# Router logits from the transposed residual in a fused attention and mixture-of-experts kernel

### What is the reference?

```python
x = x + tanh(g_xattn) * attention(layernorm(x), ctx)        # the residual, x1 in the kernel
h = layernorm(x)                                            # y in the kernel
scores  = sigmoid(h @ w_gate.T)                             # the router's logits, 16 experts
# the best two of four groups by the sum of their two best scores, then the best four experts
weights = chosen scores / (their sum + 1e-6)
g = silu(einsum('th,efh->tef', h, w1_e))
u = einsum('th,efh->tef', h, w3_e)
routed = einsum('tef,ehf,te->th', g * u, w2_e, combine)     # combine holds the weights
out = x + tanh(g_ffn) * (routed + shared(h))
```

### Which lines change?

The logits no longer come from y. TensorE turns x1 apart (`turn_x1`), multiplies it in float32 with a gate matrix whose mean over the features is taken out (`center_gate`, one matmul with `minus_center`, so the sign is turned too), and ScalarE multiplies by the reciprocal deviation when it reads the logits; in the first half it takes the exponential in the same instruction. Before, a logit was three products of rounded parts of y and the gate. `turn_y` now turns y alone. The calls move: the first half's router parts 0 and 1 run within the attention of the last batch, parts 2 and 3 after it; `attend(3)`, `residual(3)` and `norm_y(3)` come ahead of the second step's `up` or right behind the first step; the second half's logits come after two spreads at step 2, and the parts of its router at steps 3, 3, 4 and 5 in place of 5, 5, 7 and 7. In the diff, lines that only declare semaphores are left out.

```diff
@@ -128,12 +127,12 @@
         yT_hi = sb("yT_hi", [P, TOKENS], F32R)
         yT_lo = sb("yT_lo", [P, TOKENS], F32R)
         wg = sb("wg", [P, EXPERTS])
-        wg_hi = sb("wg_hi", [P, EXPERTS], F32R)
-        wg_lo = sb("wg_lo", [P, EXPERTS], F32R)
+        minus_center = sb("minus_center", [P, P])
+        wg_mid = sb("wg_mid", [P, EXPERTS])
...
@@ -473,23 +475,30 @@
                     act.wait_ge(s_attn, j)
                 nc.scalar.copy(oT[:, :], ps_o[:, 0:SEQ]).then_inc(s_oT, 1)
 
+            def move_x1(j):
+                act.wait_ge(s_x1T, j + 1)
+                nc.scalar.copy(x1T[:, SEQ * j:SEQ * (j + 1)], ps_m[:, SEQ:2 * SEQ]).then_inc(s_x1T_sb, 1)
+
             def move_y(j):
-                a = SEQ * j
                 act.wait_ge(s_yT, j + 1)
-                nc.scalar.copy(yT_hi[:, a:a + SEQ], ps_m[:, 0:SEQ]).then_inc(s_yTact, 1)
-                nc.scalar.copy(x1T[:, a:a + SEQ], ps_m[:, SEQ:2 * SEQ]).then_inc(s_yTact, 1)
-
-            def move_logits(j):
+                nc.scalar.copy(yT_hi[:, SEQ * j:SEQ * (j + 1)], ps_m[:, 0:SEQ]).then_inc(s_yThi, 1)
+
+            def scale_logits(j):
+
                 act.wait_ge(s_logit, j + 1)
-                nc.scalar.copy(logit_sb[:, QT * j:QT * j + QT, :].rearrange("p a b -> p (a b)"),
-                               ps_m[:, 0:QT * EXPERTS]).then_inc(s_logit_sb, 1)
-
-            def exp_logits(h):
-                act.wait_ge(s_logit_sb, QT * (h + 1))
-                if h >= 1:
-                    act.wait_ge(s_comb, h)
-                nc.scalar.activation(expneg[:], logit_sb[:, HTILES * h:HTILES * (h + 1), :], ACT.Exp,
-                                     scale=-1.0).then_inc(s_expneg, 1)
+                act.wait_ge(s_rstd2, j + 1)
+                early_half = j < BATCHES // HALVES
+                for qt in range(QT):
+                    t = QT * j + qt
+                    nc.scalar.activation((expneg if early_half else logit_sb)[:, t % HTILES, :],
+                                         ps_m[:, qt * EXPERTS:(qt + 1) * EXPERTS],
+                                         ACT.Exp if early_half else ACT.Copy,
+                                         scale=rstd2[:, t:t + 1]).then_inc(s_logit_sb, 1)
+
+            def exp_logits():
+                act.wait_ge(s_logit_sb, TILES)
+                act.wait_ge(s_comb, 1)
+                nc.scalar.activation(expneg[:], logit_sb[:], ACT.Exp).then_inc(s_expneg, 1)
 
             cT_high(0, 0)
             act.wait_ge(s_wqk, 1)
@@ -533,12 +542,14 @@
                         act.wait_ge(s_tg, 1)
                         nc.scalar.activation(wv_sb[:, :], wv_sb[:, :], ACT.Copy,
                                              scale=tgates[:, 0:1]).then_inc(s_wvg, 1)
+                    if b >= 2 and qt == 1:
+                        move_x1(b - 2)
                     for g in before:
                         move_pair(g)
                     if b == 1 and qt == 1:
                         move_x(2)
-                    if b == 3 and qt == 0:
-                        move_logits(0)
+                    if b >= 2 and qt == 1:
+                        scale_logits(b - 2)
                     for g in after[:1]:
                         move_pair(g)
                     if b == 1 and qt == 1:
@@ -557,28 +568,28 @@
 
             first = PAIRS * (BATCHES - 1)
             move_pair(first)
-            move_logits(1)
             move_pair(first + 1)
-            exp_logits(0)
             move_o(2)
             silu_of(0)
             move_pair(first + 3)
             silu_of(1)
+            move_x1(2)
             move_pair(first + 4)
+            scale_logits(2)
+            z_high(0)
             move_y(2)
-            z_high(0)
-            move_logits(2)
             move_o(3)
             move_comb(0)
             for i in range(2, STEPS):
                 if i == TURN_Y3:
                     move_y(3)
                 silu_of(i)
-                if i == LOGITS3:
+                if i == 2:
+                    move_x1(3)
 
                     nc.scalar.activation(scrap[:, :], tgates[:, 0:1], ACT.Exp)
-                    move_logits(3)
-                    exp_logits(1)
+                    scale_logits(3)
+                    exp_logits()
                 if i - 1 < STEPS - END_STEPS:
                     z_high(i - 1)
                 if i == FT:
@@ -692,7 +703,7 @@
 
             def yT_low(j):
                 a = SEQ * j
-                dve.wait_ge(s_yTact, 2 * (j + 1))
+                dve.wait_ge(s_yThi, j + 1)
                 nc.vector.tensor_tensor(yT_lo[:, a:a + SEQ], ps_m[:, 0:SEQ], yT_hi[:, a:a + SEQ].bitcast(F32),
                                         ALU.subtract).then_inc(s_yTlo, 1)
 
@@ -714,7 +725,10 @@
             def router(h, part):
                 if part == 0:
 
-                    dve.wait_ge(s_expneg, h + 1)
+                    if h == 0:
+                        dve.wait_ge(s_logit_sb, HTILES)
+                    else:
+                        dve.wait_ge(s_expneg, 1)
                     route(nc.vector.tensor_scalar(r_den[:], expneg[:], 1.0, None, ALU.add))
                     route(nc.vector.reciprocal(r_sig[:], r_den[:]))
                     sg = r_sig[:].rearrange("p t (g m) -> p (t g) m", g=GROUPS)
@@ -768,6 +782,9 @@
                                             ALU.subtract).then_inc(s_comb, 1)
 
 
+            dve.wait_ge(s_ident, 1)
+            nc.vector.tensor_scalar(minus_center[:, :], ident[:, :], -1.0, 1.0 / D, ALU.mult,
+                                    ALU.add).then_inc(s_center, 1)
             nc.vector.memset(cT_hi[:, :, KEYS:KEYS_EVEN].bitcast(F32), 0.0).then_inc(s_tailz, 1)
             nc.vector.memset(cT_lo[:, :, KEYS:KEYS_EVEN].bitcast(F32), 0.0).then_inc(s_tailz, 1)
             router_constants()
@@ -829,63 +846,61 @@
                         move_pair(g)
                     if b >= 2 and qt == 0:
                         attention_sum(b - 2)
+                    chunk_maximum(b, qt, 2)
+                    maximum(b, qt)
                     if b >= 2 and qt == 1:
                         norm_y(b - 2)
-                    chunk_maximum(b, qt, 2)
-                    maximum(b, qt)
                     if b == 1 and qt == 0:
                         x_stats(2)
                     if b == 1 and qt == 1:
                         q_low(2)
                     for n, g in enumerate(after):
                         move_pair(g)
+                        if n == 0 and b == 2 and qt == 0:
+                            dve.wait_ge(s_wgc, 1)
+                            nc.vector.tensor_copy(wg_mid[:, :], ps_m[:, 0:EXPERTS]).then_inc(s_wgmid, 1)
                         if n == 1 and b >= 2 and qt == 0:
                             residual(b - 2)
+                        if n == 1 and b == 3 and qt == 1:
+                            router(0, 0)
+                    if b == 3 and qt == 1:
+                        router(0, 1)
                     if b >= 2 and qt == 1:
                         yT_low(b - 2)
                     if b == 1 and qt == 0:
                         norm_x(2)
                     if qt == 1 and b >= 1:
                         w_high(b - 1)
-                    if b == 2 and qt == 0:
-                        dve.wait_ge(l_wg, 16)
-                        nc.vector.tensor_copy(wg_hi[:, :], wg[:, :]).then_inc(s_wghi, 1)
-                        dve.wait_ge(s_wghi, 1)
-                        nc.vector.tensor_tensor(wg_lo[:, :], wg[:, :], wg_hi[:, :].bitcast(F32),
-                                                ALU.subtract).then_inc(s_wglo, 1)
                     if b == 3 and qt == 0:
                         dve.wait_ge(s_fill, 5)
                         nc.vector.tensor_copy(sel[:, :], sel_raw).then_inc(s_sel, 1)
             first = PAIRS * (BATCHES - 1)
             attention_sum(2)
             attention_sum(3)
-            router(0, 0)
+            router(0, 2)
             move_pair(first + 2)
             gate(0)
             residual(2)
-            router(0, 1)
+            router(0, 3)
             norm_y(2)
             move_pair(first + 5)
-            router(0, 2)
             move_pair(first + 6)
             yT_low(2)
-            router(0, 3)
             for i in range(1, STEPS):
-                if i != FT - 1:
-                    gate(i)
+                if i == 3:
+                    router(1, 0)
+                gate(i)
+                if i == 1:
+                    residual(3)
                 combine(i)
-                if i == TURN_Y3 - 3:
-                    residual(3)
-                if i == TURN_Y3 - 2:
+                if i == 1:
                     norm_y(3)
                 if i == TURN_Y3 - 1:
                     yT_low(3)
-                if i == LOGITS3:
-                    router(1, 0)
                     router(1, 1)
-                if i == LOGITS3 + 2:
-                    gate(FT - 1)
+                if i == TURN_Y3:
                     router(1, 2)
```

(81 more changed lines are left out.)

### What does the profiler show before the change?

The page is one execution under the profiler, slowest core; times in us unless marked ns, Lnnn a source line. Parts: engine busy times, 40 slices in busy tenths (PEclk is TensorE's granted clock), DMA queues, the critical chain, the costliest instruction groups (busy, mean ns, idle before and its releaser), DMA issues.

```text
span 122.6 us, 1929 instructions
## 1 busy us (share of the span) xinstructions
PE 111.4 (91%) x584; PEld 93.7 (76%) x584; DVE 88.8 (72%) x255; ACT 66.0 (54%) x145; POOL 50.5 (41%) x51
## 2 busy tenths in 40 slices
PE   5959989979999999999999998969998969999990
PEld 5739967939989889899988897848876658888850
DVE  2478967817759949595669993998999958765442
ACT  4354998378197182918593235329955265634400
POOL 2240913099946606230360240283443447466400
DMA  3999799940024000000000000000000000020002
GB/s 90 317 367 282 279 415 407 409 190 16 0 36 165 0 0 0 0 0 0 5 0 0 0 3 0 0 0 5 0 0 0 0 0 5 0 86 0 5 3 86
DMA packets 4067, 9.71 MB, mean 79 GB/s; under 512 B 852, under 2 KB 2520, under 8 KB 4056
## 3 DMA queue, kind: packets, MB, share of 16 engines
q1 hardware_dynamic: 3768, 9.45, 21.2%
q10 hardware_dynamic: 288, 0.13, 0.4%
HBM read 9.06 MB, written 0.52 MB: 78 GB/s over the span
## 4 chain that ended last, share of the span: by engine, by line
PE 55%; DVE 18%; DMA 13%; issue 5%; ACT 4%; POOL 2%; DVEq 1%; ACTq 0%; SPq 0%
PE ps_x L970 15%; DMA cT<-in_ctxT 11%; PE ps_x L954 8%; PE ps_s L900 6%; PE ps_s L902 6%; PE ps_s L901 6%; DMA x_sb<-in_x 2%; PE ps_x L1049 2%; DVE y L690 2%; PE ps_x L1070 2%; POOL rstd L367 2%; PE ps_x L1072 2%; PE ps_x L1069 2%; DVE probs L797 2%; PE ps_x L991 2%
## 5 line engine op out<-in xcount | busy, mean ns | idle before, releaser
L970 PE MATMUL ps_x<-pT,cN 128*128 128x256 f32 (+1 forms) x104 | 26.9, 381 | 0.2
L420 POOL TENSOR_TENSOR z_lo<-probs,z_hi 128x512 fp32r<-128x512 f32 x11 | 14.3, 1297 | 14.3 <-ACT z_hi L519 14.3
L970 PEld LDWEIGHTS ps_x<-pT,cN 128*128 128x128 f32 (+1 forms) x104 | 17.7, 190 | 2.0 <-issue 0.7
L954 PE MATMUL ps_x<-ident,probs 128*128 128x128 f32 (+1 forms) x104 | 16.1, 274 | 0.5 <-ACT probs L456 0.5
L646 DVE TENSOR_REDUCE chunk_max<-ps_s 128x1 f32<-128x800 f32 (+2 forms) x21 | 14.3, 706 | 2.8 <-PE ps_s L902 2.6
L797 DVE TENSOR_TENSOR probs<-probs,ps_s 128x512 f32<-128x512 f32 (+1 forms) x17 | 11.0, 654 | 6.9 <-PE ps_s L902 5.1
L456 ACT ACTIVATE probs<-ps_s,neg_max 128x800 f32<-128x800 f32 (+2 forms) x21 | 14.6, 708 | 2.3 <-DVE neg_max L652 2.2
L367 POOL TENSOR_TENSOR rstd<-vareps,neghalf 128x2 f32<-128x2 f32 (+1 forms) x7 | 6.3, 901 | 22.8 <-DVE vareps L614 22.7
L468 ACT COPY pT<-ps_x 128x512 f32<-128x512 f32 x16 | 9.4, 585 | 11.6 <-PE ps_x L954 11.5
L513 ACT ACTIVATE probs<-ps_s 128x512 f32<-128x512 f32 (+1 forms) x19 | 10.9, 578 | 8.4 <-PE ps_s L902 8.2
L900 PE MATMUL ps_s<-yT_hi,w_hi 128*128 128x512 f32 x36 | 14.8, 412 | 0.5 <-DVE probs L797 0.5
(11 more groups left out here) (128 smaller groups left out, 222.3 us busy)
## 6 DMA issues: line engine op xcount, KB each, us to landing
cN<-in_ctxN SPq DMA_DIRECT2D x4, 768.0 KB
cT<-in_ctxT SPq DMA_DIRECT2D x3, 800.5 KB, 11.4
w_raw<-in_w1T SPq DMA_DIRECT2D x1, 576.0 KB, 11.4
w_raw<-in_w3T SPq DMA_DIRECT2D x1, 576.0 KB, 12.4
w_raw<-in_w2T SPq DMA_DIRECT2D x1, 576.0 KB, 3.7
out_T<-xnT SPq DMA_DIRECT2D x4, 128.0 KB, 1.8
cT<-in_ctxT SPq DMA_DIRECT2D x1, 400.0 KB, 3.7
x_sb<-in_x SPq DMA_DIRECT2D x2, 128.0 KB, 3.3
```

What stands on the lines that cost most here:

```text
L420: nc.gpsimd.tensor_tensor(z_lo[:, k, :], z[i % Z_RING], z_hi[:, k, :].bitcast(F32), ALU.subtract).then_inc(s_zlo, 1)
L954: ins = nc.tensor.transpose(ps_t[0:rows(t), g % 2, o:o + P], probs[:, b % 2, qt, t * P:t * P + rows(t)], ident[:, :])
L970: ins = nc.tensor.matmul(ps_o[:, 0:SEQ], cN[0:r, b, t * D:(t + 1) * D], pT[0:r, g % PT_RING, n * SEQ:(n + 1) * SEQ], start=(t == 0), stop= ...
```

### How long did it take before?

| what | value |
|---|---|
| median of 3 runs (lowest to highest) | 123.57 us (123.25 to 125.37) |
| profiled execution: time, span | 124.3 us, 122.6 us |
| granted TensorE clock | 1.0 of full speed |
| TensorE matmul busy | 111.4 us (91%) |
| VectorE, ScalarE, GpSimd busy | 88.8, 66.0, 50.5 us |
| chain that ended last, by engine | TensorE 55%, VectorE 18%, DMA 13%, issue 5%, ScalarE 4% |
| 512-column matmul of a step, in the chain | 0.23 us |
| `gate` or `combine` of 512 columns on VectorE | 0.69 us |
| `turn_comb(0)`, `turn_comb(1)` begin at | 74.21, 99.00 us |
| router of the first half, parts 0 to 3 | 62.39 to 74.15 us, with other work between |
| router of the second half, parts 2 and 3 | 95.01 to 98.25 us |

### Faster or slower?

Change in run time: -1.4%.

| | before | after |
|---|---|---|
| median (lowest to highest) | 123.82 us (123.25 to 125.37) | 121.77 us (121.14 to 122.36) |
| profiled execution: time, span | 124.3, 122.6 us | 121.14, 119.4 us |

The ratio is 0.9857, with a 95% interval of 0.9824 to 0.9891: 1.8 us less, by 1.3 to 2.2. It compares fast runs alone, and the 125.37 us of before is a slow one, so the 1.8 us are less than the 2.05 between the medians. A second comparison gave 121.54 against 123.41 us, ratio 0.9833 (0.979 to 0.9875).

A forecast was written before the change was run, and what follows sets the result against it. TensorE, working almost without a break, was taken to bound the kernel. Gains of 0.7 + 0.4 + 1.2 + 1.1 + 0.5 = 3.9 us, less about 2.1 coming back, gave some 1.8 us: 121.8 us, between 119.7 and 123.7.

The forecast's parts named there:

- The waits that go: TensorE's waits for last y (1.2 us), two router turns (1.1, 0.4) and a gate (0.5), counted as gain.
- TensorE's own work, 0.7 us less: Logits on TensorE: two float32 matmuls for six products save 0.22 us four times, less about 0.2 for the centred gate.
- What comes back, 2 to 2.5 us of waits for gated tiles: Steps 6 to 8: new TensorE waits, as the second router's four parts crowd VectorE in steps 3 to 5.
- The early first router: First router done well before its turn on TensorE, so the 0.4 us wait there goes.
- the adverse case: Late yT_low holds first up by 1.5 us, second router's waits reach 4 us: about 125.2 us; slower given 0.11.

### Why was the prediction right in its time and wrong in two of its terms?

The time, 121.77 us, is within the range of 119.7 to 123.7 us and next to the 121.8 us that was forecast. The mechanism was the forecast one: TensorE bounds the kernel, and the change takes away its waits for VectorE. Two terms were wrong in size, a third was missing, and the errors of the first two had opposite signs. That the forecast came within 0.1 us is therefore partly luck: with the measured terms (3.2 us of waits that go, 1.06 that stay or come, about 0.1 of work) the sum would have been 2.2 to 2.3 us less, not 1.8.

**Main cause.** The time fell because TensorE waits less for VectorE. Before, it stood still for 3.2 us from 40 us on; in the kernel after it stands still for 1.06 us. From the third batch's first score to the second half's first output the traces took 89.79 and 87.47 us, 2.32 us less, and about 2.2 of that are waits. Two moves carry it. With only the last batch's projection, residual and norm moved forward in the old kernel, the time was 121.93 us against 123.58 (ratio 0.9843, 0.9773 to 0.9912), and the trace 1.43 us shorter: the 1.2 us wait of the last turn of y was gone, and the other three waits stood. With only the second half's router parts put back in the new kernel, the trace was 0.94 us longer (the time 122.34 us against 121.77): waits of 0.8 us for a gated tile (for VectorE's `gate` to free the part of PSUM that the next `up` writes) and 1.1 us at the second turn of the router's result stood where 0.7 us had been.

**The waits that go: right.** The prediction said that the waits of 1.2, 1.1, 0.5 and 0.4 us go. None of the four is left in its place. The 1.2 us one had, by the traces, a cause that the prediction did not name: before, the norm of y took 2.16 us on VectorE, where it met two of GpSimd's subtractions; moved ahead of them it took 0.60 us. The 1.56 us difference is more than the whole wait. That GpSimd slowed it, and that this stretch made the wait, is read from the traces and not shown by an experiment; the norm was not slowed or sped up by itself.

**TensorE's own work, 0.7 us less: wrong.** The step was that two float32 matmuls for six small ones save 0.22 us per batch and that this comes off the time. In the attention the saving itself was larger, 0.36 us in place of 0.78, but almost none of it reached the time. With the new logits alone in the old kernel the time hardly moved (123.44 against 123.58 us, ratio 0.9975, 0.9936 to 1.0015). TensorE did reach the first `up` 0.67 us sooner, but its waits for VectorE grew from 3.2 to 3.9 us: what TensorE saved ahead of a wait, the wait took back. In the whole change TensorE's work beside its waits is shorter by only about 0.1 us (2.32 less 2.2). Two places where the rest went show in the trace, both at moves by ScalarE. The last batch's logits start 0.05 us after ScalarE has moved x1, and from the start of the pair of spreads ahead of them to their own start it is 0.71 us, where that pair took 0.46 before. The last batch's projection starts 0.05 us after ScalarE's move of the attention's result and 0.62 us after the first turn of the router's result, where the next instruction came 0.41 us after that turn before. What else took it was not measured apart.

**What comes back, 2 to 2.5 us of waits for gated tiles: wrong, too large.** The step was that all four parts of the second half's router, 7.9 us of VectorE, meet 2.7 us of room in three steps and a lead of 2.5 us. The waits were 0.58 and 0.15 us, in steps 6 and 7. The parts took 6.8 us (2.27, 2.12, 1.48 and 0.94) instead of 7.9, and the lead was larger than estimated: VectorE's three steps with the parts among them lasted from 78.46 to 89.69 us, 11.2 us, while three steps of TensorE are 6.9. It fell back 4.3 us, and TensorE waited for 0.73 of it, which leaves some 3.6 us of lead (an estimate from these numbers). The first gated tile that TensorE had to wait for was asked for at 84.75 us (85.33 less 0.58), 6.3 us after the router began at 78.46. Between them VectorE had to do two gates, one combine and the low part of y, 2.4 us, so 3.9 us were free for the 4.4 us of the first two parts: the missing 0.5 us is the wait.

**The early first router: a term that was missing.** The sum counted the 0.4 us wait at the first turn as gain and a later low part of y, which the first `up` needs, only as the adverse case, at 1.5 us. That hold at the first `up` did come. The profile books it as 0.33 us, but it cost about 0.7: the `up` starts 0.93 us after the instruction ahead of it starts, and 0.24 us before the change. With the first router put back to its old place the trace was as long as that of the whole change (87.45 and 87.47 us): its stages were 0.68 us shorter, then 0.96 longer, then 0.21 shorter. So this move gave nothing that a trace shows. The medians side by side, 121.05 with it put back and 121.54 without, leave open whether it costs something; the difference lay in the first 30 us, where the two programs do the same.

### What carries over to other kernels?

Where an engine is busy almost throughout and still waits for a second engine a few times, first ask of each wait whether the work that ends it can be issued earlier: here one call of the last batch and what hangs on it were worth 1.4 of the 2.3 us. Then ask what the earlier work holds up in its turn: the first router, done early, took away a wait at one place and made a hold at another that cost about as much. Work saved on the busy engine ahead of such a wait shows in the waits, not in the time, until the wait itself is moved. When long work is put into a pipeline, count the room from its start to the moment at which the first delayed tile is asked for, step by step, instead of from average slack.

### What did the runs show of the hardware?

Some VectorE instructions on SBUF took two to four times as long while GpSimd ran a subtraction: the norm of y 2.16 us instead of 0.60, and the four `r_masked` instructions 1.08 us while GpSimd worked from 82.91 to 84.26 us, against 0.43 us for the same four of the first router, with GpSimd idle. Others did not: a `MATCH_REPLACE8` took 0.17 us beside a subtraction (at 86.78 us) and 0.16 without (at 64.51). The rows of `r_masked` in the first and in the second router of after, and GpSimd's row beside the second:

```profile
59.80 0.43 DVE L755 SCALAR_TENSOR_TENSOR r_masked<-r_rank,r_sig 128x16 f32<-128x16 f32 x4
...
83.47 1.08 DVE L755 SCALAR_TENSOR_TENSOR r_masked<-r_rank,r_sig 128x16 f32<-128x16 f32 x4
```

```profile
82.91 1.35 POOL L422 TENSOR_TENSOR z_lo<-probs,z_hi 128x512 fp32r<-128x512 f32 x1 [0.39 <-ACT z_hi L528]
```

A `combine` of 512 columns, one of whose inputs lies in PSUM, took 0.69 us both with GpSimd beside it (at 81.49 us) and without (at 85.31). The profile books the longer times as busy time of VectorE, not as a wait.

The Trainium skill, page "SBUF — State Buffer", section "SBUF: two separate sides", says that VectorE and GpSimd share a pair of ports under an exclusive lock, which a VectorE instruction needs when it runs in a two-port mode or has two SBUF inputs while GpSimd reads SBUF, and which whoever starts first keeps for its whole instruction. The traces agree with that in `r_masked`, which has two SBUF inputs (1.08 against 0.43 us), and in `combine`, one of whose inputs lies in PSUM (0.69 us either way); no run here shows in which mode the norm of y ran.
